# The low-rank product by U on all 128 rows in place of two pairs on half rows

**Trace summary.** One profiled execution on the slowest core, in us unless ns is written; L12 is line 12 of the kernel. 1 busy time (PEld: TensorE's weight loads), 2 busy tenths in 40 slices (PEclk: granted clock), 3 DMA queues, 4 the chain that ended last, 5 costly groups with the idle time before them and its releaser, 6 DMA issues.

```text
span 778.4 us, 13752 instructions
## 1 busy us (share of the span) xinstructions
PE 758.5 (97%) x4724; PEld 643.6 (83%) x4724; DVE 646.7 (83%) x1640; ACT 577.5 (74%) x1025; POOL 75.8 (10%) x125
## 2 busy tenths in 40 slices
PE   4899999999999999999999999999999999999997
PEld 4688888888888888888888888898888888888886
DVE  6668888987898878988789887898879899989755
ACT  5798757777777777876887767977778775767985
POOL 4101100100010000101010010110101010000000
PEclk9999999999999999999999999999999999999999
DMA  5402000000110001100011001000000000000001
GB/s 179 156 1 82 1 2 1 1 2 1 55 55 1 1 1 55 55 2 0 1 55 56 0 1 48 34 2 1 1 28 29 1 1 1 20 9 29 28 28 54
DMA packets 8405, 21.01 MB, mean 27 GB/s; under 512 B 896, under 2 KB 1296, under 8 KB 8336
## 3 DMA queue, kind: packets, MB, share of 16 engines
q1 hardware_dynamic: 8016, 19.08, 7.0%
q10 hardware_dynamic: 320, 1.07, 0.4%
HBM read 11.75 MB, written 8.39 MB: 26 GB/s over the span
## 4 chain that ended last, share of the span: by engine, by line
PE 93%; DVE 3%; DMA 2%; ACT 1%; issue 1%; POOL 0%; SPq 0%; DVEq 0%; ACTq 0%; POOLq 0%
PE bank L1095 31%; PE bank L1075 30%; PE bank L1129 10%; PE bank L1114 6%; PE bank L1052 6%; PE bank L1084 5%; PE bank L1063 4%; DMA X<-in_x_dram 1%; DMA fc_in<-in_w_fc_dram 1%; ACT r L736 1%; DVE xn L872 0%; PE bank L1136 0%; DVE Y L956 0%; DVE fc_in L818 0%; PE bank L1122 0%
## 5 line engine op out<-in xcount | busy, mean ns | idle before, releaser
L1095 PE MATMUL bank<-projT,r2h 128*128 128x256 f32 x1024 | 254.2, 287 | 0.3 <-DVE r2l L891 0.3
L1095 PE MATMUL bank<-projT,r2l 128*128 128x256 f32 x1024 | 246.6, 279 | 0.0
L736 ACT ACTIVATE r<-bank,fc_scale 128x512 f32<-128x512 f32 x256 | 157.1, 689 | 101.1 <-PE bank L1084 88.7
L891 DVE TENSOR_TENSOR r2l<-r,r2h 128x512 fp32r<-128x512 f32 x256 | 173.6, 686 | 69.8 <-ACT r L746 69.1
L1095 PEld LDWEIGHTS bank<-projT,r2h 128*128 128x128 f32 x1024 | 192.6, 188 | 17.6 <-issue 11.6
L1075 PE MATMUL bank<-xh,fcT 128*128 128x512 f32 x512 | 203.3, 397 | 0.0
L1075 PE MATMUL bank<-xl,fcT 128*128 128x512 f32 x512 | 202.2, 395 | 0.0
L1095 PEld LDWEIGHTS bank<-projT,r2l 128*128 128x128 f32 x1024 | 192.5, 188 | 2.3
L746 ACT ACTIVATE r<-r 128x512 f32<-128x512 f32 x256 | 162.0, 633 | 8.1
L743 ACT ACTIVATE r2h<-r 128x512 fp32r<-128x512 f32 x256 | 160.2, 626 | 0.0
L1075 PEld LDWEIGHTS bank<-xl,fcT 128*128 128x128 f32 x512 | 96.1, 188 | 20.5
(11 more groups left out here) (119 smaller groups left out, 932.0 us busy)
## 6 DMA issues: line engine op xcount, KB each, us to landing
out_dram<-X SPq DMA_DIRECT2D x32, 256.0 KB, 2.2
X<-in_x_dram SPq DMA_DIRECT2D x15, 512.0 KB, 4.7
proj_in<-in_w_proj_dram SPq DMA_DIRECT2D x1, 1024.0 KB, 9.8
X<-in_x_dram ACTq DMA_DIRECT2D x1, 512.0 KB, 6.4
fc_in<-in_w_fc_dram SPq DMA_DIRECT2D x1, 512.0 KB, 6.1
fc_in<-in_w_fc_dram ACTq DMA_DIRECT2D x1, 512.0 KB, 8.7
X<-in_Wc_dram SPq DMA_DIRECT2D x1, 512.0 KB, 3.7
rows_in<-in_rows_dram SPq DMA_DIRECT2D x1, 384.5 KB, 10.3
```

Source lines behind the costliest of these rows:

```text
L736: nc.scalar.activation(r[t % QUAD][:, :], work[s.bank][:, :], ACT.Relu, scale=fc_scale[:, s.j:s.j + 1]).then_inc(relu_done, 1)
L891: nc.vector.tensor_tensor(r2l[t % R2][:, :], r[t % QUAD][:, :], r2h[t % R2][:, :].bitcast(F32), ALU.subtract).then_inc(r2l_done, 1)
L1095: last = nc.tensor.matmul(acc[c // 2][:, (c % 2) * D:(c % 2 + 1) * D], half[t % R2][:, c * P:(c + 1) * P], projT[:, s.j, :], start=(s.j == ...
```

**Timings so far.**

- median of 3 runs: 780.26 us
- the profiled execution's own time: 780.2 us
- its span: 778.4 us
- granted TensorE clock, share of full: 0.999
- TensorE (PE) busy: 758.5 us, 97%
- TensorE weight loads (PEld) busy: 643.6 us, 83%
- VectorE (DVE) busy: 646.7 us, 83%
- ScalarE (ACT) busy: 577.5 us, 74%
- GpSimd (POOL) busy: 75.8 us, 10%

**Reference program.**

```python
def _bitlinear(x, w_latent):
    scale = clip(mean(abs(w_latent), axis=1, keepdims=True), 1e-05, None)
    tern = clip(round(w_latent / scale), -1.0, 1.0)
    return x @ (tern * scale).T

def ffn(x, fast_b, w_fc, w_proj, u, v, gate):
    h = _bitlinear(x, w_fc) + gate * (x @ v.T @ fast_b.T @ u.T)   # rank 16
    r = maximum(h, 0.0)
    return _bitlinear(r * r, w_proj)

x = x + 0.5 * ffn(layernorm(x), ...)      # x: 8 x 1024 x 256, hidden 1024
x = x + attn(layernorm(x), ...)           # tanh scores, cumulative softmax pooling
x = x + 0.5 * ffn(layernorm(x), ...)
```

**Modification.** In V the eight blocks of 16 columns are ordered as two halves; within each half two blocks are high and two low. z then has the high parts of its own values in rows 0 to 63 and what they leave out in rows 64 to 127: ScalarE writes the whole of `zt`, and VectorE replaces the upper half with the difference from PSUM. The buffer `zh`, the column `low_rows` and the two operations that made it are gone. In U high and low blocks alternate over all 128 rows. A visit has four products with 128 rows each in place of four with 64 rows, two on the lower and two on the upper row half of the array. The order of the steps is unchanged.

```diff
@@ -429,8 +428,6 @@
         xh = [sb(f"xh{n}", [P, KT, G], F32R) for n in range(2)]
         xl = [sb(f"xl{n}", [P, KT, G], F32R) for n in range(2)]
         zt = [sb(f"zt{n}", [P, G], F32R) for n in range(2)]
-        zh = sb("zh", [P, G], F32R)
-        low_rows = sb("low_rows", [P, 1])
         r = [sb(f"r{n}", [P, G]) for n in range(QUAD)]
         r2h = [sb(f"r2h{n}", [P, G], F32R) for n in range(R2)]
         r2l = [sb(f"r2l{n}", [P, G], F32R) for n in range(R2)]
@@ -645,15 +642,14 @@
                                                 exponent[:, :], ALU.pow).then_inc(rstd_done, 1)
                     elif s.name == "factors" and s.number == 0:
                         pool.wait_ge(vf_ready, 1)
-                        blocks_of = V[:, :, :].rearrange("p k (a q r) -> p k a q r", q=4, r=R)
+                        blocks_of = V[:, :, :].rearrange("p k (a t b r) -> p k a t b r", t=2, b=2, r=R)
                         for k in range(KT):
-                            def of_all(a, m):
-                                return a[:, k, :].rearrange("p (a q r) -> p a q r", a=1, q=1)\
-                                    .to_broadcast([P, 2, m, R])
-                            nc.gpsimd.tensor_copy(blocks_of[:, k, :, 0:2, :], of_all(vh, 2).bitcast(F32))
-                            nc.gpsimd.tensor_copy(blocks_of[:, k, :, 3:4, :], of_all(vh, 1).bitcast(F32))
-                            last = nc.gpsimd.tensor_tensor(blocks_of[:, k, :, 2:3, :], of_all(vf, 1),
-                                                           of_all(vh, 1).bitcast(F32), ALU.subtract)
+                            def four(a):
+                                return a[:, k, :].rearrange("p (a b r) -> p a b r", a=1, b=1)\
+                                    .to_broadcast([P, 2, 2, R])
+                            nc.gpsimd.tensor_copy(blocks_of[:, k, :, 0, :, :], four(vh).bitcast(F32))
+                            last = nc.gpsimd.tensor_tensor(blocks_of[:, k, :, 1, :, :], four(vf),
+                                                           four(vh).bitcast(F32), ALU.subtract)
                         last.then_inc(v_ready, 1)
                     elif s.name == "factors":
                         t0, t1 = (s.number - 1) * HT // 2, s.number * HT // 2
@@ -665,12 +661,12 @@
                         then(nc.gpsimd.tensor_copy(uh[:, t0:t1, :], us[:, t0:t1, :]))
                         then(nc.gpsimd.tensor_tensor(ul[:, t0:t1, :], us[:, t0:t1, :], uh[:, t0:t1, :].bitcast(F32),
                                                      ALU.subtract))
-                        rows_of = u_nat[:, t0:t1, :].rearrange("p t (a q r) -> p t a q r", q=4, r=R)
-                        for q, part_of_u in enumerate((uh, ul, uh, uh)):
+                        pairs = u_nat[:, t0:t1, :].rearrange("p t (m two r) -> p t m two r", two=2, r=R)
+                        for n, part_of_u in enumerate((uh, ul)):
                             last = nc.gpsimd.tensor_copy(
-                                rows_of[:, :, :, q, :],
-                                part_of_u[:, t0:t1, :].rearrange("p t (a r) -> p t a r", a=1)
-                                .to_broadcast([P, HT // 2, 2, R]).bitcast(F32))
+                                pairs[:, :, :, n, :],
+                                part_of_u[:, t0:t1, :].rearrange("p t (m r) -> p t m r", m=1)
+                                .to_broadcast([P, HT // 2, P // (2 * R), R]).bitcast(F32))
                         last.then_inc(u_ready, 1)
             do(all_steps())
 
@@ -726,8 +722,7 @@
                                 .then_inc(hi_done, 1)
                     elif s.name == "z":
                         wait(act, z_done, s.group + 1)
-                        wait(act, zl_done, s.group)
-                        nc.scalar.activation(zh[:, :], work[s.bank][:, :], ACT.Copy)\
+                        nc.scalar.activation(zt[s.group % 2][:, :], work[s.bank][:, :], ACT.Copy)\
                             .then_inc(zh_done, 1)
                     elif s.name == "relu":
                         t = s.tile
@@ -880,10 +875,9 @@
                                 .then_inc(turn_taken, 1)
                     elif s.name == "z":
                         wait(dve, zh_done, s.group + 1)
-
-                        nc.vector.scalar_tensor_tensor(zt[s.group % 2][:, :], zh[:, :].bitcast(F32),
-                                                       low_rows[:, 0:1], work[s.bank][:, :],
-                                                       ALU.mult, ALU.add).then_inc(zl_done, 1)
+                        low = zt[s.group % 2][P // 2:P, :]
+                        nc.vector.tensor_tensor(low, work[s.bank][P // 2:P, :], low.bitcast(F32), ALU.subtract)\
+                            .then_inc(zl_done, 1)
                     elif s.name == "square":
                         t = s.tile
                         wait(dve, r2h_done, t + 1)
@@ -993,11 +987,6 @@
                                                                   own[:, c, :], ALU.mult, ALU.add)
                         last.then_inc(pre_done, 1)
             dve.wait_ge(const_done, 2)
-
-            then(nc.vector.tensor_reduce(
-                low_rows[:, :], ident[:, :].rearrange("p (a q r) -> p a q r", q=4, r=R)[:, :, 3, :],
-                AX_XY, ALU.add))
-            then(nc.vector.tensor_scalar(low_rows[:, :], low_rows[:, :], -1.0, None, ALU.mult))
             nc.vector.tensor_copy(tri[:, :], tri_f[:, :])
             for padded in e_in:
                 nc.vector.memset(padded[:, 0:PAD], 0.0)
@@ -1077,11 +1066,9 @@
                     elif s.name == "visit":
                         if s.j == QUAD - 1:
                             wait(pe, zl_done, s.group + 1)
-
                         for i, there in enumerate(s.banks):
-                            rows = slice(i % 2 * P // 2, (i % 2 + 1) * P // 2)
                             cols = slice((s.j - QUAD + 1 + i) * P, (s.j - QUAD + 2 + i) * P)
-                            nc.tensor.matmul(work[there][:, :], U[rows, cols], zt[s.group % 2][rows, :],
+                            nc.tensor.matmul(work[there][:, :], U[:, cols], zt[s.group % 2][:, :],
                                              start=False, stop=True).then_inc(up_done, 1)
                     elif s.name == "down":
                         t, g = s.tile, s.group
```

More of the change, by code:

```diff
@@ L12 @@
 AX_X = mybir.AxisListType.X
-AX_XY = mybir.AxisListType.XY
 P = 128
```

**Effect.** About level: a run takes 0.39% more time than it did.

The changed kernel takes 783.48 us (median of six runs, 782.94 to 783.74) against 780.28 us beside it: a ratio of 1.0039, 95% interval 1.0029 to 1.0049. The sign was right, and the forecast growth of 5.7 us nearly twice too large.

What follows compares the result with a forecast made beforehand. TensorE was taken to bound the kernel where the change acts (busy 97%). 63 visits x (0.27 us longer - 0.18 given back) = 5.7 us, so 780.3 + 5.7 = 786.0 us, range 783.5 to 790.

Steps and rivals of the forecast that it cites:

- forecast from the up products: At each visit: sixteen all-row L1075 products take 3.72 us, 0.2325 each, so four should take 0.93, 0.27 more.
- The part that comes back: Behind each visit: dear transposes (0.15 more) and down products (0.20 more) become cheaper, giving back about 0.18 us.
- the forecast's lines: Chain behind a visit, kernel before: eight transposes 1.02 us against 0.87 elsewhere, eight down products 1.14 against 0.94.
- 63 count: Whole kernel: one of 64 visits lies in the opening, so 63 x (0.27 - 0.18) = 5.7 us more.
- the first somewhat earlier: Relus on ScalarE: a visit's first product lands somewhat earlier, its fourth later; ScalarE has room, so no cost.
- the side steps: VectorE's z split gets a little shorter and some GpSimd copies go; counted as nothing.
- the forecast's way to a faster kernel: Gaps around half-row visits cost twice what the pieces show, or dropped VectorE and GpSimd work shortens the opening: 779 us.
- its first condition: Around the half-row visits: the gaps cost twice what the pieces of the chain show.
- The rival of 797 us: Dear instructions behind a visit have another cause and stay dear: 780.3 + 63 x 0.27 = 797 us.

**Why the prediction was right in sign and too large.**

The forecast said: TensorE bounds the kernel; a visit (four U products) grows from 0.66 to 0.93 us; 0.18 us come back because half-row products make their neighbours dear; 63 visits count; 63 x 0.09 = 5.7 us, 786.0 us. Measured were 3.2 us, 783.48 us.

**The main cause of the loss is the form of the four products: 2.9 of the 3.2 us.** With the half-row pairs replaced by products on all 128 rows in the kernel before, and z, buffers and layouts left alone (the visits then add another sum), the kernel took 783.07 us against 780.15. The other 0.3 us or so come up to the end of the opening: with the whole change, and the dropped buffers allocated again, the kernel took 783.35 us, and its trace was later by 0.39 us up to there and by no more behind it. Which part of the change costs that is open. The two row halves shared the array: with all four products on one half, the terms of the other half left out, the visit took 1.12 us in place of 0.66 and the kernel 806.96 us. On all rows each product takes its own 0.233 us, 0.93 per visit, as forecast from the up products.

**The part that comes back was right too.** In most places it measured what the trace before had: behind a half-row visit eight transposes took 1.02 us and eight down products 1.14; behind a full-row visit 0.87 and 0.94. The dear ones stayed at 1.02 and 1.14 with all four products on one half, so the price belongs to going to half rows and back, not to the pairing. In a few places the forecast's lines had missed a little: 24 products by W1 (the hidden products) near 90, 613 and 668 us took 2.83 us in the kernel before and 2.80 with full-row visits alone. The Trainium skill, page "TensorEngine Tiling (Array Packing)", section "Key Properties", says that a change of tiling mode drains TensorE; the trace agrees, with an idle 0.36 us ahead of the visit's first weight load at 307.91 us before and none at the same visit after. The same skill, page "TensorE: Matmul & The Clock Gate", section "Part 3: Packing small matmuls — row/col tiling", has products on different row groups running at the same time; here two pairs take 0.66 us with the switch, against 1.12 on one half.

**The step that failed is "63 count", with a flat price.** It put TensorE's extra time into the total wherever it arose. Taking the starts of the visits from both traces, the last visit starts 3.02 us later with full-row visits alone, against the forecast's 5.7. A stretch here runs from the start of one visit to the start of the next:

- 49 stretches behind the opening and without the running total (of the pooling, one per batch) cost 3.64 us: 34 with down products behind the visit at 0.056 each and 15 with transposes behind it at 0.115. The flat 0.09 gives 4.41, so that is 0.8 us of the miss. The two prices were in the lines of the kernel before (0.27 - 0.20 = 0.07 and 0.27 - 0.15 = 0.12), and the dearer neighbour, which gives more back, is the more frequent one: weighted so they give 4.18. The other 0.5 us is that the two prices measured less than these lines had, in part in the few places just named.
- The other 14 visits, one ahead of each of the eight stretches with the running total, one ahead of each of the five of the opening, and the first, should have cost 1.26 us by that price. They came to -0.62: -0.61, -0.10 and 0.09. That is 1.9 us of the miss. The forecast took a single visit as lying in the opening. In the opening two of the five stretches got shorter: in the one from 36 us 16 down products took 1.87 in place of 2.30 us, in the one from 65 us 24 hidden products 2.94 in place of about 3.25. Why was not tested.

In the eight stretches TensorE's work isn't what sets the start of the total in the kernel before: its first product waits for `yl`, the low part of its operand, which VectorE makes. In five of them the wait is short. VectorE's last operation on `yl` ends at 386.29 us in one, and the weight load of the total (L1136) starts at 386.35, 0.24 behind the load before it:

```profile
386.14 0.15 DVE L965 TENSOR_TENSOR yl<-e_sum,yh 128x1 fp32r<-128x1 f32 x1
386.11 0.19 PEld L1095 LDWEIGHTS bank<-projT,r2l 128*128 128x128 f32 x1
386.35 0.19 PEld L1136 LDWEIGHTS bank<-yh,tri 128*128 128x128 f32 x1
```

With full-row visits alone the load (there L1135) follows 0.11 behind the one before it:

```profile
387.74 0.19 PEld L1094 LDWEIGHTS bank<-projT,r2l 128*128 128x128 f32 x1
387.85 0.19 PEld L1135 LDWEIGHTS bank<-yh,tri 128*128 128x128 f32 x1
```

That piece of the chain of waits took 0.24 us before and 0.12 with full-row visits, so the extra 0.12 us of TensorE's work fell into a wait that was there already, and these five stretches changed by -0.01 to 0.02 us. In the other three (around 117, 650 and 695 us) the stretch got shorter, by 0.14 to 0.25 us. The chain of waits of the kernel before shows where to look: it leaves TensorE at the visit (L1084) and goes through ScalarE (relu L736) and VectorE to the total. Around 117 us:

```profile
117.06 0.47 PE bank L1084 x2
117.53 0.01 ACT r L736
...
119.94 0.50 ACT xnTh L725
...
124.69 0.42 DVE yl L964
...
125.23 0.39 PE bank L1136
```

The same stretch with full-row visits alone (L1083 visit, L1052 transposes, L1128 mix products, L1135 the total): TensorE holds the chain until its mix products end, and only the last 2 us go through VectorE.

```profile
117.22 0.93 PE bank L1083 x4
118.15 0.87 PE bank L1052 x8
119.02 4.22 PE bank L1128 x18
...
125.20 0.39 PE bank L1135
```

The first relu starts when the first product of the visit has landed. Without the gap ahead of the visit that is earlier. The four relus on ScalarE's timeline (start, length, what, idle before), first before, then with full-row visits alone:

```profile
117.52 2.43 ACT L736 ACTIVATE r<-bank,fc_scale 128x512 f32<-128x512 f32 x4 [2.38 <-PE bank L1084]
```

```profile
117.49 2.42 ACT L736 ACTIVATE r<-bank,fc_scale 128x512 f32<-128x512 f32 x4 [2.19 <-PE bank L1083]
```

Counted from the visit's start on the chain, the relus begin 117.52 - 117.06 = 0.46 us after it before and 117.49 - 117.22 = 0.27 with full-row visits. So a visit that is 0.27 us longer releases ScalarE 0.19 us sooner. From the visit to the total the chain takes 125.23 - 117.06 = 8.17 us before and 125.20 - 117.22 = 7.98 with full-row visits, again 0.19. Around 650 us TensorE itself stands idle for 0.54 us in the kernel before, until the first relu has read its bank, and the relu begins 0.47 us after the visit's start before and 0.27 with full-row visits:

```profile
649.58 0.47 PE bank L1084 x2
650.05 0.69 ACT r L736
650.78 3.07 PE bank L1129 x12
```

```profile
652.62 0.25 PE bank L1083
652.89 0.70 ACT r L736
653.63 3.07 PE bank L1128 x12
```

The forecast had seen "the first somewhat earlier" and booked it at nothing. That these stretches hang on the relus was tested: with full-row visits and each relu made to wait for all four products, so that the first starts about 0.70 us later, the kernel took 797.39 us, and the eight stretches got 0.47 to 0.70 us longer each. Many of the other 49 got longer too, by up to 0.45 and by 7.7 us together, so the eight are not the only ones near that limit. No kernel had the relus earlier with TensorE's work unchanged, so the 0.19 us is read from the traces and not shown by a run of its own.

**A rival that fell: that the other products became faster.** In the trace after, 18 mixes (products by Wc) take 4.12 us in place of 4.20, which looks like the missing gain. But with full-row visits alone they take 4.19 and the time is 783.07 us, no longer than with the change, and with half-row visits in the changed kernel (half of each visit's terms left out) they take 4.13. The cause of that rate is the address of the buffers (below), and its other side, 24 hidden products at 2.83 in place of 2.80, offsets it: with the dropped buffers put back the time is 783.35 us against 783.48 for the change.

**Right at the side steps:** the shorter z operation on VectorE and the fewer copies on GpSimd gave nothing behind the opening: with the dropped buffers put back, 56 of the 57 stretches there are those of full-row visits alone to within 0.04 us. They didn't make the opening shorter either, as the forecast's way to a faster kernel had it: the second visit starts 0.31 us later with the change. That way's 779 us also doesn't follow from its first condition: twice 0.18 us given back makes 780.3 + 63 x (0.27 - 0.36) = 774.6. The rival of 797 us, dear neighbours that stay, was excluded by the trace after (0.87 and 0.94).

**What to carry to other kernels.**

Half-row pairs are worth keeping if the pair's saving exceeds the cost of going to half rows and back; here four half-row products and their switch cost 0.66 us plus 0.15 to 0.20 behind, and four on all rows 0.93, so the pairs win by 0.06 to 0.12 us per visit, and one visit per four tiles already bundles the switches. When a change adds a little to TensorE in many places, don't multiply it by the count: sort the places by what stands behind them, and take out those where the chain of waits leaves the engine or where its next piece is longer than its work, for there the extra time falls into a wait. Look also at when the first result of a bundle lands, not only the last: another engine starts on it.

**What the runs showed of the hardware that I had not expected.**

Removing two buffers, one of 512 float32 values per partition and one of a single value, changed the rate of TensorE's products far away from their use, with the granted clock at 0.999 in both kernels: 18 mixes 4.12 in place of 4.20 us, 24 hidden products 2.83 in place of 2.80, 32 down products 3.77 in place of 3.74. Allocating the two again, unused, brought 4.19, 2.80 and 3.74 back. An unused buffer changes nothing but where the buffers behind it lie, so I call the cause the addresses. The form of the visit had no part in the rate of the mixes: 4.12 to 4.14 without the two buffers and 4.19 to 4.22 with them, for half-row and full-row visits. For the 24 hidden products it had one in some places: near 90, 613 and 668 us of the kernel before they took 2.83 there too, and 2.80 with full-row visits at the same addresses. With full-row visits the gains and losses cancel (783.35 us with the buffers, 783.48 without). With half-row visits the changed kernel took 781.24 us against 780.15 for the kernel before; of the 1.03 us by which its last visit starts later, 0.63 lie up to the end of the opening, where the full-row kernel was late with the buffers put back too. The other 0.4 may come from the addresses, but a half-row kernel with the buffers put back was not run. Which buffer's address matters, and why the rate changes, stays open.
